# Output projection of the grouped attention: two fp32 products a unit in place of six fp16 ones

## Chip, cores and metric

One NeuronCore of a Trainium2 chip runs the whole program in one launch. The metric is the device time of one execution in microseconds (us). TensorE (PE, its weight loads PEld), VectorE (DVE), ScalarE (ACT), GpSimd (POOL) and SyncE (SP, which here only issues DMAs) run side by side and meet at semaphores.

## The reference

Four layers act on x of 4 x 256 tokens with 256 columns, each as x + layer(normalised x): a product in emulated fp8, a ternary-weight feed-forward layer ("FFN0" below), a quantised cross attention, and a block of grouped attention with a mixture of 16 experts behind it. The change lies in the grouped attention:

```python
h = _rms(x, ln_w)
q = (h @ wq).reshape(B, S, NHEADS, HEAD_DIM)     # 32 heads of 64
k = (h @ wk).reshape(B, S, KVHEADS, HEAD_DIM)    # 8 groups, 4 heads each
v = (h @ wv).reshape(B, S, KVHEADS, HEAD_DIM)
...
attn = softmax(causal scores)
o = jnp.einsum('bhqk,bkhd->bqhd', attn, v).reshape(B, S, NHEADS * HEAD_DIM)
x = x + o @ wo                                    # wo: 2048 x 256, float32
```

## The kernel before

All engines' programs are written out by hand, in order, with semaphores between them. Most products are made of fp16 halves: an fp32 operand is split into `hi` (cast to fp16) and `lo` (the rest, cast to fp16), and a product is hi·hi + hi·lo + lo·hi, three fp16 matmuls accumulated in PSUM. Weights are multiplied by WS = 64 ahead of the split.

**Weights.** While FFN0 runs, SP loads the attention's weights through two staging buffers in five steps (`FW = 5`: wq in two steps, wk with wv, wo in two). At FFN0 units 4, 6, 8, 10 and 12 (`FW_AT`) POOL writes the hi half of a step (line 709, 128x2048), and two units later VectorE writes the lo half (line 1272). FFN0 has 16 units: TensorE makes gate and up (L1682), ScalarE a silu (L885), VectorE the product h0 (L1264), ScalarE its hi half and its square (L876, L879), POOL its lo half (L703), TensorE the sums of squares (L1691, fp32 with one moving column). After eight units comes the down product (L1704), and then VectorE adds it to x (L1243).

**Attention.** A unit is one batch, one of 8 groups (4 heads) and one block of 128 tokens: 64 units, run in a software pipeline. In iteration i TensorE does, in this order: `a_turn(i-2)` (L1921, fp32 transposes of the normalised probabilities), `a_score(i)` (L1904 to L1906), token turns (L1882) and projections (L1737) of coming batches in most iterations of the first three batches and of some of the last, `a_values(i-2)` (L1938, fp32, 64 output columns a head, into PSUM bank 5) and `out_projection(i-3)` (L1954, into bank 6, accumulated over a batch). Even units have 128 keys, odd ones 256. ScalarE copies bank 5 to `ot_hi` (`output_hi`, L997), does the exponentials (L1006) and copies the second half of the turned probabilities (L991). VectorE copies the first half (L1440), takes reciprocals (L1444), writes `ot_lo` from bank 5 and `ot_hi` (`output_lo`, L1448), takes the maxima of the scores (L1433) and does the first part of the rotary embedding. `a_values` of the next unit and the out projection both wait for `a_o_read`, which `output_lo` counts up.

At the end, VectorE adds three batches of attention output to x (L1485) in iteration 64, and the last batch after the last out projection (L1455). Then follow the router and the experts.

Of the kernel before, what the change touches and what calls it, by code (L numbers as in the profile page):

```python
# [4 lines left out]
F32 = mybir.dt.float32  # L5
F16 = mybir.dt.float16
# [3 lines left out]
ALU = mybir.AluOpType  # L10
ACT = mybir.ActivationFunctionType
AX = mybir.AxisListType

P = 128
B, S, D = 4, 256, 256
TOKENS = B * S
T = TOKENS // P
KB = D // P
TB = S // P
# [16 lines left out]
PIECES = 3  # L36
# [9 lines left out]
AU = NG * TB  # L46
QF = NH * HD
OB = QF // P
NE = 16
TOP_K = 4  # L50
WS = 64.0
# [59 lines left out]
def build(nc, a, out):  # L111
    top = ExitStack()
    with top:
# [3 lines left out]
        def sem(name):  # L117
            return top.enter_context(nc.semaphore(name))
# [3 lines left out]
        xn = sb("xn", [P, T, D], F32)  # L122
# [100 lines left out]

        wq_hi = carver(16384, 18432)([KB, QF], F16)
        wq_lo = carver(18432, 20480)([KB, QF], F16)
        wo_hi = carver(14336, 16384)([OB, D], F16)
        wo_lo = carver(9216, 11264)([OB, D], F16)
        ckv = carver(20480, 22528)
        wkv_hi = ckv([2, KB, NG * HD], F16)
        wkv_lo = ckv([2, KB, NG * HD], F16)  # L230
# [22 lines left out]
        c3 = carver(0, 9216)  # L253
        qt = c3([NH, S], F16)
        kat = [c3([NG, S], F16) for _ in range(2)]
        kbt = [c3([NG, S], F16) for _ in range(2)]
        ot_hi = c3([4, 2, P], F16)
        ot_lo = c3([4, 2, P], F16)
        c4 = carver(11264, 14336)
        ap_ = [c4([GH, S], F32) for _ in range(3)]  # L260
        c5 = carver(28672, 37888)
# [171 lines left out]
        a_rec = sem("a_rec")  # L433
        a_o_read = sem("a_o_read")
        a_norm = sem("a_norm")
        ot_hi_ready = sem("ot_hi_ready")
        wo_out = sem("wo_out")
        x4_added = sem("x4_added")
        logits_out = sem("logits_out")
# [34 lines left out]

        block = top.enter_context(nc.Block())

        FW = 5
        FW_DMAS = [1, 1, 2, 1, 1]
        FW_AT = [4, 6, 8, 10, 12]
        FW_LAG = 2  # L480

        def bank_like(bank, dst):
# [49 lines left out]
        def stage_parts(a, i):  # L532
            st = stage[:, i % 2, :]
            if i < 2:
                return [(st, a["wq"].rearrange("(k p) h -> k p h", p=P)[i])]
            if i == 2:
                halves = st.rearrange("p (w k h) -> p w k h", w=2, k=KB)
                return [(halves[:, j, :, :], a[n].rearrange("(k p) h -> p k h", p=P)) for j, n in enumerate(("wk", "wv"))]
            o = (i - 3) * (OB // 2)
            return [(st.rearrange("p (o d) -> p o d", d=D),  # L540
                     a["wo"].rearrange("(o p) d -> p o d", p=P)[:, o:o + OB // 2, :])]

        def stage_target(i, hi):
            if i < 2:
                return (wq_hi if hi else wq_lo)[:, i, :]
            if i == 2:
                return (wkv_hi if hi else wkv_lo).rearrange("p w k h -> p (w k h)")
            o = (i - 3) * (OB // 2)
            return (wo_hi if hi else wo_lo)[:, o:o + OB // 2, :].rearrange("p o d -> p (o d)")

        def stage_wait(eng, i):
            eng.wait_ge(stage_loaded[i % 2], 16 * sum(FW_DMAS[i % 2:i + 1:2]))
# [25 lines left out]
        def _(sp):  # L578
# [22 lines left out]
            for i in range(FW):  # L601
                if i == 0:
                    sp.wait_ge(w0_cast, 2 * PIECES)
                if i >= 2:
                    sp.wait_ge(fw_ready, i - 1)
                for dst, src in stage_parts(a, i):
                    sp.dma_start(dst, src).then_inc(stage_loaded[i % 2], 16)
            sp.wait_ge(ffn0_added, CHUNKS)
            sp.dma_start(mask, a["mask"].rearrange("b (t p) l -> p b t l", p=P)).then_inc(xw_loaded, 16)
            sp.wait_ge(src_ready, 2)  # L610
# [224 lines left out]
        def _(act):  # L835
# [154 lines left out]
                    act.wait_ge(a_o, u - 1)  # L990
                nc.scalar.activation(apt[:, u % 2, 1, :], ps[:, 4, :], ACT.Copy).then_inc(a_pt2, 1)  # L991

            def output_hi(u):
                act.wait_ge(a_o, u + 1)
                if u >= 4:
                    act.wait_ge(wo_out, u - 3)
                nc.scalar.activation(ot_hi[:, u % 4, :, :].rearrange("p o q -> p (o q)"), ps[:, 5, 0:2 * P], ACT.Copy)\  # L997
                    .then_inc(ot_hi_ready, 1)

            def exponentials(u):  # L1000
                L = (u % TB + 1) * P
# [13 lines left out]
                token_hi(n)  # L1015
            for i in range(UNITS + 3):
                if i >= 3:
                    output_hi(i - 3)
                if 2 <= i < UNITS + 2 and i % 2:
                    pt_second(i - 2)  # L1020
                for n in sides_at(i - 1) if i else []:
                    token_hi(n)
                for r in turns_at(i - 1) if i else []:
                    if TURNS[r][4] == "act":
                        turned_tokens(r)
                if i < UNITS:
                    exponentials(i)
# [44 lines left out]
        def _(vec):  # L1072
# [370 lines left out]
                vec.wait_ge(a_exp, GH * (u + 1))  # L1443
                nc.vector.reciprocal(arec[:, u % 4, :], asum[:, u % 4, :]).then_inc(a_rec, 1)  # L1444

            def output_lo(u):
                vec.wait_ge(ot_hi_ready, u + 1)
                nc.vector.tensor_tensor(ot_lo[:, u % 4, :, :].rearrange("p o q -> p (o q)"), ps[:, 5, 0:2 * P],  # L1448
                                        ot_hi[:, u % 4, :, :].rearrange("p o q -> p (o q)"), ALU.subtract)\
                    .then_inc(a_o_read, 1)  # L1450

            def add_attention(b):
                vec.wait_ge(wo_out, (b + 1) * AU)
                for t in range(TB):
                    nc.vector.scalar_tensor_tensor(xn[:, b * TB + t, :], ps[:, 6, t * D:(t + 1) * D], 1.0 / WS,  # L1455
                                                   xn[:, b * TB + t, :], ALU.mult, ALU.add).then_inc(x4_added, 1)
                vec.wait_ge(x4_added, (b + 1) * TB)
                for t in range(TB):
                    stat(b * TB + t, xn)
# [7 lines left out]
            for i in range(UNITS + 3):  # L1467
                if 2 <= i < UNITS + 2:
                    pt_first(i - 2)
                if 1 <= i <= UNITS:  # L1470
                    row_reciprocal(i - 1)
                if i >= 3:
                    output_lo(i - 3)
                if i < UNITS:
                    score_max(i)
                if i > AU and i % AU == 3:
                    add_attention(i // AU - 1)
                for r in turns_at(i):
                    if TURNS[r][4] == "vec":
                        turned_tokens(r)  # L1480
                for n in sides_at(i):
                    if n in ROPES:
                        rope(n)
                if i == UNITS:
                    nc.vector.tensor_tensor(x[:, 0:T - TB, :], x[:, 0:T - TB, :], xn[:, 0:T - TB, :], ALU.add)  # L1485
# [143 lines left out]
        def _(pe):  # L1629
# [313 lines left out]
            def out_projection(u):  # L1943

                b, g, t = u // AU, u % AU // TB, u % TB
                pe.wait_ge(a_o_read, u + 1)
                if u % AU == 0 and b:
                    pe.wait_ge(x4_added, b * TB)
                for o in range(2):
                    hi, lo = ot_hi[:, u % 4, o, :], ot_lo[:, u % 4, o, :]  # L1950
                    for l, r in ((hi, wo_hi), (hi, wo_lo), (lo, wo_hi)):
                        first = u % AU == 0 and o == 0 and l is hi and r is wo_hi
                        final = u % AU == AU - 1 and o == 1 and l is lo
                        last = mm(ps[:, 6, t * D:(t + 1) * D], l, r[:, g * 2 + o, :], start=first, stop=final)  # L1954
                last.then_inc(wo_out, 1)

            for n in sides_at(-1):
# [181 lines left out]
```

## Time and profile before

| | us |
|---|---|
| median of 3 runs | 881.85 |
| range of the runs | 881.7 to 883.77 |
| the profiled execution | 883.15 |
| its span, first to last instruction | 881.3 |

| engine | busy us of the span | share |
|---|---|---|
| TensorE, matmul | 636.0 | 72% |
| TensorE, weight load | 454.9 | 52% |
| VectorE | 577.5 | 66% |
| ScalarE | 461.9 | 52% |
| GpSimd | 487.2 | 55% |

The shares are means over stages with different limits: FFN0 up to about 150 us, cross attention to about 340 us, grouped attention to about 662 us, experts after that. A matmul's record lasts longer than the distance to the next one, since matmuls overlap; the distance from start to start is the price in a series. A row calls line 1954 of the kernel L1954. In a chain of waits each row is start, length and what set the pace; "issue" is time in which the engine waited for nothing that the profile shows.

### The profile page before, as it was taken

The numbers are of one execution on the slowest core, as the hardware profiler recorded it, in microseconds if no ns is written. First come the engines' busy times: TensorE is split into PE (matmuls) and PEld (weight loads), VectorE is DVE, ScalarE is ACT, GpSimd is POOL, SyncE is SP. The second block draws the span as 40 slices with busy tenths as digits, with TensorE's granted clock in tenths as the row PEclk, the third lists the DMA queues.
The fourth block names the chain that finished last, engine by engine and source line by source line (L and its number), as shares of the span: only waits on it lengthen the run. The fifth ranks groups of instructions, "written<-read, shape, count | busy, mean of one in ns | idle before, by whom it ended". The sixth has DMA issues, their size and how long they took to land.

```text
span 881.3 us, 16838 instructions
## 1 busy us (share of the span) xinstructions
PE 636.0 (72%) x5889; PEld 454.9 (52%) x5889; DVE 577.5 (66%) x1427; ACT 461.9 (52%) x1245; POOL 487.2 (55%) x431
## 2 busy tenths in 40 slices
PE   0215996476787546799999999998872588888770
PEld 0103665355565434586777777777762255545440
DVE  5998668786887778565675677566557643433444
ACT  4713542284775513476667667666642155545550
POOL 1463763099999722474665676466333355655540
PEclk9998998698989968799999999999996599989995
DMA  9400121245766420000000000003009122222327
GB/s 284 157 1 0 53 92 48 72 125 182 223 188 200 160 102 7 1 2 2 1 2 1 2 1 2 1 2 141 5 1 366 51 75 81 83 86 77 79 68 244
DMA packets 39915, 71.99 MB, mean 82 GB/s; under 512 B 5024, under 2 KB 31392, under 8 KB 39328
## 3 DMA queue, kind: packets, MB, share of 16 engines
q1 hardware_dynamic: 35232, 58.03, 19.6%
q0 software_dynamic: 4608, 12.98, 5.1%
q8 instruction: 44, 0.72, 0.3%
q14 instruction: 31, 0.25, 0.1%
HBM read 49.96 MB, written 21.04 MB: 81 GB/s over the span
## 4 chain that ended last, share of the span: by engine, by line
PE 48%; DVE 18%; POOL 12%; issue 9%; ACT 5%; DMA 4%; another core or an unknown queue 2%; SPq 1%; POOLq 0%; DVEq 0%; ACTq 0%
PE ps L1737 8%; PE ps L2032 6%; PE ps L1954 5%; PE ps L1938 5%; PE ps L1921 4%; PE ps L2055 3%; PE ps L1882 2%; POOL arena L743 2%; PE ps L1704 2%; PE ps L1906 2%; PE ps L1904 2%; PE ps L1664 2%; POOL arena L739 2%; PE ps L1682 1%
## 5 line engine op out<-in xcount | busy, mean ns | idle before, releaser
L788 POOL TENSOR_TENSOR arena<-arena,tiny 128x512 f32<-128x512 f32 x64 | 93.9, 1468 | 87.3 <-DVE tiny L1444 87.3
L1006 ACT ACTIVATE arena<-ps,tiny 128x128 f32<-128x128 f32 (+1 forms) x256 | 104.3, 420 | 48.7 <-DVE tiny L1433 48.4
L1440 DVE COPY arena<-ps 128x512 f32<-128x512 f32 x64 | 44.3, 692 | 84.0 <-PE ps L1921 84.0
L2032 PE MATMUL ps<-arena 128*128 (+1 forms) x288 | 77.3, 409 | 4.2 <-issue 4.0
L821 POOL DMA_INDIRECT y_store<-arena x48 | 47.6, 991 | 55.6 <-DVE arena L1606 49.2
L1737 PE MATMUL ps<-arena,xt_hi 128*128 128x512 f16 (+1 forms) x224 | 64.5, 373 | 3.6 <-DVE xt_lo L1226 3.0
L815 POOL DMA_INDIRECT arena<-h_store,arena x48 | 47.1, 982 | 33.6 <-DVE arena L1566 19.2
L1580 DVE SCALAR_TENSOR_TENSOR ps<-ps,arena 128x256 f32<-128x256 f32 x48 | 20.8, 433 | 68.0 <-ACT arena L1061 42.5
L1938 PE MATMUL ps<-arena 128*64 128x128 f32 x768 | 56.5, 282 | 8.3 <-DVE arena L1448 8.3
L1433 DVE TENSOR_REDUCE tiny<-ps 128x4 f32<-128x512 f32 x64 | 60.9, 952 | 1.2 <-PE ps L1906 0.9
L782 POOL TENSOR_TENSOR arena<-arena 128x512 f32<-128x512 f32 x34 | 43.2, 1270 | 31.3 <-DVE arena L1415 31.3
L1904 PE MATMUL ps<-arena 128*128 128x128 f16 (+1 forms) x256 | 58.5, 247 | 0.2 <-ACT arena L985 0.2
L1906 PE MATMUL ps<-arena 128*128 128x128 f16 (+1 forms) x256 | 58.5, 247 | 0.0
L922 ACT ACTIVATE arena<-arena 128x256 f32<-128x256 f32 x128 | 54.6, 507 | 2.8 <-DVE arena L1339 2.4
L1954 PE MATMUL ps<-arena 128*128 128x256 f16 x384 | 53.0, 274 | 2.0 <-DVE xn L1455 1.8
L1938 PEld LDWEIGHTS ps<-arena 128*64 128x64 f32 x768 | 41.2, 137 | 24.5 <-issue 12.9
L776 POOL TENSOR_TENSOR arena<-arena 128x512 f16<-128x512 f32 x36 | 41.7, 1158 | 21.2 <-ACT arena L975 11.8
L1921 PE MATMUL ps<-ident,arena 128*128 128x128 f32 x384 | 53.0, 274 | 0.4 <-POOL arena L788 0.4
L1006 ACT ACTIVATION_READ_ACCUMULATOR arena<-ps,tiny 128x1 f32 x256 | 52.1, 204 | 0.0
L1905 PE MATMUL ps<-causal,ident_bf 128*128 128x128 bf16 x256 | 51.7, 220 | 0.0
L1044 ACT ACTIVATE arena<-ps 128x512 f16<-128x512 f16 x48 | 28.7, 597 | 34.5 <-PE ps L2009 28.3
L1339 DVE CUSTOM_DVE_ANT_0 arena<-ps,arena 128x256 f32<-128x256 f32 x128 | 46.7, 420 | 0.0
(294 smaller groups left out, 1837.0 us busy)
## 6 DMA issues: line engine op xcount, KB each, us to landing
e_store<-arena SPq DMA_DIRECT2D x16, 768.0 KB, 4.2
arena<-e_store SPq DMA_DIRECT2D x16, 768.0 KB, 7.3
xn<-w_dram SPq DMA_DIRECT2D x24, 256.0 KB, 4.6
work<-w_dram SPq DMA_DIRECT2D x24, 256.0 KB, 4.7
arena<-w_gate_up_t_dram SPq DMA_DIRECT2D x2, 1024.0 KB, 8.9
arena<-wq_dram SPq DMA_DIRECT2D x2, 1024.0 KB, 8.4
arena<-wo_dram SPq DMA_DIRECT2D x2, 1024.0 KB, 5.5
work<-y_store SPq DMA_DIRECT2D x4, 512.0 KB, 6.6
```

The lines of the kernel that those rows point to most:

```text
L788: nc.gpsimd.tensor_tensor(p, p, arec[:, u % 4, :].unsqueeze(2).broadcast_to([P, GH, L]), ALU.mult)\
L922: nc.scalar.activation(xp[:, i % 2, h, :], masked[:, i % 2, h, :], ACT.Exp, bias=xnm[:, i % 4, h:h + 1], scale=-1.0).then_inc(x_exp, 1)
L1006: nc.scalar.activation(ap_[u % 3][:, h, 0:L], head_scores(u, h), ACT.Exp, bias=anm[:, u % 4, h:h + 1], accum_out=asum[:, u % 4, h:h + 1]). ...
L1433: nc.vector.tensor_reduce(anm[:, u % 4, :].rearrange("p (m h) -> p m h", m=u % TB + 1), scores, AX.X, ALU.max, negate=True).then_inc(a_max, 1)
L1737: last = mm(dst, l, r, start=(n == 0), stop=(n == 3 * len(pairs) - 1))
L1904: mm(dst, q, kat[b % 2][:, g, 0:L], start=True, stop=False)
L1905: mm(dst[:, t * P:L], ident_bf[:, :], causal[:, :], start=False, stop=False)
L1906: last = mm(dst, q, kbt[b % 2][:, g, 0:L], start=False, stop=True)
L1921: last = nc.tensor.transpose(ps[:, 3 + k, h * P:(h + 1) * P], ap_[u % 3][:, h, k * P:(k + 1) * P], ident[:, :])
L1938: last = mm(ps[half * HD:(half + 1) * HD, 5, pair * P:(pair + 1) * P], av[b % 2][:, k, g * HD:(g + 1) * HD], apt[:, u % 2, k, h * P:(h + 1 ...
L1954: last = mm(ps[:, 6, t * D:(t + 1) * D], l, r[:, g * 2 + o, :], start=first, stop=final)
L2032: last = mm(ps[:, 2 + i % 2, :], xg[:, i % 2, x_half * KB + k, :], weights(hidden_weights(slot, w_half, k), i), start=(n == 0), stop=(n == 5))
```

## The change

The out projection takes the attention output and wo as fp32. ScalarE's copy of bank 5 writes an fp32 tile `ot` and counts `a_o_read` up itself; VectorE's `output_lo` is gone. TensorE does two fp32 matmuls a unit (128x128 stationary, 128x256 moving) in place of six fp16 ones. The two staged steps of wo, with their POOL and VectorE work, are gone; SP loads wo straight into place once the FFN0 weights are ready (`w0_ready`), and TensorE waits for it once, ahead of the first out projection. wo is no longer multiplied by 64, so the last factor of the addition is 1.

```diff
-        wo_hi = carver(14336, 16384)([OB, D], F16)
-        wo_lo = carver(9216, 11264)([OB, D], F16)
+        wo32 = [carver(at, at + 2048)([OB // 2, D], F32) for at in (9216, 14336)]
...
-        ot_hi = c3([4, 2, P], F16)
-        ot_lo = c3([4, 2, P], F16)
+        ot = c3([4, 2, P], F32)
...
-        FW = 5
-        FW_DMAS = [1, 1, 2, 1, 1]
-        FW_AT = [4, 6, 8, 10, 12]
+        FW = 3
+        FW_DMAS = [1, 1, 2]
+        FW_AT = [4, 6, 8]
...
                 for dst, src in stage_parts(a, i):
                     sp.dma_start(dst, src).then_inc(stage_loaded[i % 2], 16)
+            sp.wait_ge(w0_ready, PIECES)
+            for i, dst in enumerate(wo32):
+                rows = a["wo"].rearrange("(o p) d -> p o d", p=P)[:, i * (OB // 2):(i + 1) * (OB // 2), :]
+                sp.dma_start(dst, rows).then_inc(mats_loaded, 16)
             sp.wait_ge(ffn0_added, CHUNKS)
...
-            def output_hi(u):
+            def output(u):
                 act.wait_ge(a_o, u + 1)
                 if u >= 4:
                     act.wait_ge(wo_out, u - 3)
-                nc.scalar.activation(ot_hi[:, u % 4, :, :].rearrange("p o q -> p (o q)"), ps[:, 5, 0:2 * P], ACT.Copy)\
-                    .then_inc(ot_hi_ready, 1)
+                nc.scalar.activation(ot[:, u % 4, :, :].rearrange("p o q -> p (o q)"), ps[:, 5, 0:2 * P], ACT.Copy)\
+                    .then_inc(a_o_read, 1)
...
-            def output_lo(u):
-                vec.wait_ge(ot_hi_ready, u + 1)
-                nc.vector.tensor_tensor(ot_lo[:, u % 4, :, :].rearrange("p o q -> p (o q)"), ps[:, 5, 0:2 * P],
-                                        ot_hi[:, u % 4, :, :].rearrange("p o q -> p (o q)"), ALU.subtract)\
-                    .then_inc(a_o_read, 1)
...
-                    nc.vector.scalar_tensor_tensor(xn[:, b * TB + t, :], ps[:, 6, t * D:(t + 1) * D], 1.0 / WS,
+                    nc.vector.scalar_tensor_tensor(xn[:, b * TB + t, :], ps[:, 6, t * D:(t + 1) * D], 1.0,
...
-                if i >= 3:
-                    output_lo(i - 3)
...
                 pe.wait_ge(a_o_read, u + 1)
...
+                if u == 0:
+                    pe.wait_ge(mats_loaded, 80)
                 for o in range(2):
-                    hi, lo = ot_hi[:, u % 4, o, :], ot_lo[:, u % 4, o, :]
-                    for l, r in ((hi, wo_hi), (hi, wo_lo), (lo, wo_hi)):
-                        first = u % AU == 0 and o == 0 and l is hi and r is wo_hi
-                        final = u % AU == AU - 1 and o == 1 and l is lo
-                        last = mm(ps[:, 6, t * D:(t + 1) * D], l, r[:, g * 2 + o, :], start=first, stop=final)
+                    last = mm(ps[:, 6, t * D:(t + 1) * D], ot[:, u % 4, o, :], wo32[g // 4][:, g % 4 * 2 + o, :],
+                              start=(u % AU == 0 and o == 0), stop=(u % AU == AU - 1 and o == 1))
                 last.then_inc(wo_out, 1)
```

## Rows read from the trace of the kernel before

**Rows 1.** Busy time by stretch: TensorE, its loads, VectorE, ScalarE, GpSimd, clock, DMA.

```profile
372.00:606.00 234.00, 221.26 (x2300) 170.98 (x2298) 153.57 (x313) 160.57 (x528) 145.32 (x111) 1.00 0.01 2
```

**Rows 2.** Out projection (L1954) alone by stretch: TensorE, loads, clock, DMA.

```profile
372.00:612.00 240.00, 41.40 (x300) 25.27 (x300) 1.00 0.02 6
```

**Rows 3.** TensorE's waits from 352 to 662 us: total, times, longest.

```profile
PE ps L1882 <- issue: 10.3, 9, 1.2
PE ps L1938 <- DVE arena L1448: 8.3, 11, 1.6
```

**Rows 4.** Chain of waits from 392 to 399 us: start, length, what.

```profile
394.94 0.76 PE ps L1954 x6
395.70 0.44 PE ps L1921 x4
396.81 1.18 issue
```

**Rows 5.** TensorE's groups by form: shapes, count, busy us, mean ns, idle before.

```profile
L1938 PE MATMUL ps<-arena 128*64 128x128 f32 x768 | 56.5, 282 | 8.3 <-DVE arena L1448 8.3
L1921 PE MATMUL ps<-ident,arena 128*128 128x128 f32 x384 | 53.0, 274 | 0.4 <-POOL arena L788 0.4
L1954 PE MATMUL ps<-arena 128*128 128x256 f16 x384 | 53.0, 274 | 2.0 <-DVE xn L1455 1.8 <-DVE arena L1448 0.2
L1906 PE MATMUL ps<-arena 128*128 128x128 f16 x128 | 23.6, 222 | 0.0
L1691 PE MATMUL ps<-ones_col,arena 128*128 128x1 f32 x128 | 16.3, 248 | 2.7 <-ACT arena L879 2.7
```

**Rows 6.** TensorE's timeline in FFN0: start, length, instruction.

```profile
92.15 0.95 PE L1691 MATMUL ps<-ones_col,arena 128*128 128x1 f32 x8
92.96 0.38 PE L1682 MATMUL ps<-xt_hi,arena 128*128 128x512 f16 x1
93.17 0.38 PE L1682 MATMUL ps<-xt_lo,arena 128*128 128x512 f16 x1
```

**Rows 7.** Matmul records of single lines, ns: shortest, median, longest.

```profile
L1954 PE MATMUL ps<-arena x384: 269/273/283, 377.7 to 660.4; 128*128 128x256 f16 x192
L1832 PE MATMUL ps<-ident,arena x32: 272/273/328, 215.7 to 301.2; 128*128 128x128 f32 x32
```

**Rows 8.** Chain of waits in the last units of the attention.

```profile
614.55 0.28 ACT arena L997
614.86 0.43 DVE arena L1448
615.29 0.14 issue
615.43 0.66 PE ps L1938 x8
```

**Rows 9.** Chain of waits where the attention ends.

```profile
653.57 3.15 DVE x L1485
657.32 0.34 DVE arena L1448
659.34 0.44 DVE arena L1448
```

**Rows 10.** Timeline of the end of FFN0, all engines.

```profile
130.88 3.23 DVE L1272 SCALAR_TENSOR_TENSOR arena<-arena 128x2048 f16<-128x2048 f32 x1 [0.64 <-POOL arena L709]
131.46 0.60 ACT L885 ACTIVATE arena<-ps 128x512 f32<-128x512 f32 x1 [0.90 <-PE ps L1682]
134.04 0.68 DVE L1264 TENSOR_TENSOR arena<-ps,arena 128x512 f32<-128x512 f32 x1
135.95 1.87 PE L1691 MATMUL ps<-ones_col,arena 128*128 128x1 f32 x8 [1.76 <-ACT arena L879]
137.68 9.35 PE L1704 MATMUL ps<-arena,work 128*128 128x256 bf16 x64
145.04 0.88 DVE L1243 SCALAR_TENSOR_TENSOR x<-ps,inv,x 128x256 f32<-128x256 f32 x2 [1.14 <-POOL inv L714]
147.06 0.88 DVE L1243 SCALAR_TENSOR_TENSOR x<-ps,inv,x 128x256 f32<-128x256 f32 x2 [1.15 <-PE ps L1704]
```

More of the change, by code:

```diff
@@ L435, in build @@
         a_norm = sem("a_norm")
-        ot_hi_ready = sem("ot_hi_ready")
         wo_out = sem("wo_out")
@@ L535, in stage_parts @@
                 return [(st, a["wq"].rearrange("(k p) h -> k p h", p=P)[i])]
[L536 to L541, printed above, removed]
+            halves = st.rearrange("p (w k h) -> p w k h", w=2, k=KB)
+            return [(halves[:, j, :, :], a[n].rearrange("(k p) h -> p k h", p=P)) for j, n in enumerate(("wk", "wv"))]
         def stage_target(i, hi):
@@ L545, in stage_target @@
                 return (wq_hi if hi else wq_lo)[:, i, :]
[L546 to L549, printed above, removed]
+            return (wkv_hi if hi else wkv_lo).rearrange("p w k h -> p (w k h)")
         def stage_wait(eng, i):
@@ L1017, in _ @@
                 if i >= 3:
-                    output_hi(i - 3)
+                    output(i - 3)
                 if 2 <= i < UNITS + 2 and i % 2:
```

## The prediction

> **What bounds the kernel now.** I read busy time by stretch first, then TensorE's waits, then the chain of waits inside the attention. From 372 to 606 us TensorE is busy 221.26 of 234 us at a granted clock of 1.00, while VectorE, ScalarE and GpSimd stand at 154, 161 and 145 us [rows 1]: this stretch is TensorE's own, and what its instructions grow by, the kernel grows by. Out projections stand there in full: 300 of the 384 records, six a unit, start before 612 us, 50 of 64 units [rows 2]. TensorE's idle time there is small and of one kind, nine waits of some 1.14 us (10.3 us) before a token turn [rows 3]; in the chain one stands at 396.81 behind the scores [rows 4]. After 612 us no projection fills TensorE, and it waits for VectorE's L1448 instead (8.3 us in 11 waits) [rows 3]: there the chain runs ScalarE L997, VectorE L1448, a hop of 0.14, TensorE's values [rows 8]. In FFN0 the chain of waits passes through the staged weight splits of wo, which I read in the timeline [rows 10].
>
> **The price of an fp32 product.** The trace has no full-width fp32 product of 256 columns; I build one from its neighbours. First, how many records a product makes: L1691 issues 16 units x 4 = 64 products and leaves 128 records; L1938 issues 32 x 4 + 32 x 8 = 384 and leaves 768; the 384 transposes of L1921 leave 384 [rows 5]. So a product is two records, a transpose one. Second, how long a record streams: an fp32 record with 128 moving columns lasts 274 ns, exactly as an fp16 record with 256 (L1954), where an fp16 record with 128 lasts 222 (L1906) [rows 5]; and four such transposes take 0.44 us in the chain, 0.109 each [rows 4]. So a record streams its columns twice, a product four times. Two records of 256 columns then each cost what an fp16 record of 512 does, from start to start 93.17 - 92.96 = 0.21 us, by the eight of a unit 0.2155 [rows 6]. Four of them: 0.862 us a unit. The six fp16 records cost 0.109 each (the 0.76 of the chain is six of these and 0.1 of the switch from the values' half-width tiles), together 0.655 [rows 4]. That is +0.207 a unit.
>
> Third, the first record behind that switch. Its weights can't be loaded under the record before: L1954's longest record, 283, is that one, 10 over the median; for fp32 weights of 128 columns the nearest such row is L1832, 328 against 273, 55 over [rows 7]. That is +0.045, so a unit costs +0.25. The loads of the other three hide: loads and matmuls of full-width fp32 weights alternate at 0.109 in the transposes [rows 4], and where nothing streams over them at 0.95 / 8, some 0.11, the price of the load itself (L1691, one column) [rows 6], half of the 0.2155 that now lies over each. Bounds for the unknown product: below, it streams only once and its load sets the price, 4 x 0.11 = 0.44, a gain of 0.2 a unit; above, every record pays stream and load, 4 x 0.327 = 1.31, a loss of 0.65. I take 0.862 and 0.045, since three forms of fp32 record agree on the double stream.
>
> The Trainium skill (page "TensorE: Matmul & The Clock Gate", section "LDWEIGHTS (loading the stationary operand)") puts a load at columns divided by 1.2 GHz, which is 107 ns here, where the row shows 55 exposed. By the page a unit would cost an estimated +0.30 and the whole sum would be some 2.4 us higher.
>
> **The main stretch.** 50 units x 0.25 = +12.6 us. Not all arrives: each of the nine waits before a token turn [rows 3] hangs on a chain that starts where the scores end and runs over VectorE's maximum, ScalarE's exponentials and its copy, with one out projection beside it on TensorE (394.94 in the cited one) [rows 4]. A longer out projection eats into the wait: 9 x 0.25 = 2.3, and three small waits of 0.12 of the same kind 0.36. VectorE's L1448 stands ahead of the maximum there, but the maximum waits for the scores of TensorE, which end no earlier, so its removal gives nothing here. Sum: +10.0.
>
> **The tail and the end.** After 612 us the chain comes back every 7.7 us, five times up to 653 us, always with L997, L1448 and the hop [rows 8]. ScalarE's copy now signals itself: 0.43 + 0.02 of L1448 goes, the hop stays, -0.45 a time; each turn of the chain holds one out projection, +0.25; the other one lies under the exponentials. 5 x (0.25 - 0.45) = -1.0. At the end VectorE's long addition L1485 starts 0.45 earlier, since it stood behind an L1448; a second L1448 of 0.34 after it, between the turned probabilities and the last values, goes too [rows 9]: -0.8. The last L1448 (0.44) goes as well [rows 9], but the last two out projections now stand back to back and fill that place with 2 x 0.9 us: +0.1. Sum: -1.7.
>
> **FFN0.** Two POOL splits (L709) and two VectorE splits (L1272) go. The first pair lies beside TensorE's gate and up of unit 14, which waits for other work: nothing. The second holds VectorE at 130.88 for 3.23 us; the silu of the last unit is out at 131.46 + 0.60 = 132.06, but h0 starts at 134.04 [rows 10]. Without the split it starts at 132.1: 1.95 earlier. The last burst of sums of squares took 1.87, twice the 0.95 of others [rows 6, 10], the lower of the clock's levels; if it finds the upper one, the down product starts 2.7 earlier. Its 64 matmuls take 9.35 because part runs at the lower level [rows 10]; at 0.109 each they would take 7.0. If the low stretch stays where it was in time, more of the product falls into it and 1.6 remains. If it does not come, TensorE is done early and VectorE's additions set the end: their first pair starts 1.95 earlier, the second follows it directly instead of at 147.06 [rows 10], 3.1 together. I take -2.3.
>
> **What costs nothing.** wo's two loads move on SP's queue: behind wk and wv they now wait for `w0_ready` instead of two splits. POOL's first split waits for the same semaphore and has gone by 97 us, so nothing queued behind them (the mask, which waits for FFN0's end) is held. They are needed at 377.7 [rows 7], over 200 us later; that wait of TensorE has no one behind it then. ScalarE's copy writes fp32 in place of fp16 with the same 128x256 read; were it 0.1 slower, it would show in the five tail turns alone, +0.5. VectorE gains 64 x 0.4 us of free time that no one in the main stretch waits for.
>
> **Sum.** +10.0 - 1.7 - 2.3 = +6.0 us. The profiled execution took 883.15, so it would take 889.1; it stood 1.3 over the median of the runs, 881.85, and against that the forecast is 887.9. A change under 0.3%, 2.6 us, could not be told from none.
>
> **Rivals.**
> (a) The fp32 record streams once and the load sets its price, 0.44 a unit. For it: loads of 0.11 and streams of 0.109 coincide for 128 columns, so the price of a transpose alone doesn't part them; against it: the records' lengths and the half-width values [rows 5]. It decides where a unit falls under 0.65. Then 50 x -0.2 = -10, the nine waits grow by 1.8, tail and end give 4.3, FFN0 2.3: 867.
> (b) Every record pays its load. In the trace the transposes speak against it [rows 4]. Then 50 x 0.65 = 32.5, less 6 in the waits, tail and end +0.7, FFN0 -2.3: +25, 907.
> The Trainium skill (same page, section "The mechanism" of Part 3) says that weight loads overlap with running matmuls only where the row groups differ; by that rule (b) would hold. The transposes, full-width one after the other, run at 0.109 with loads of about that price, so this trace does not bear it out.
> (c) TensorE's idle 12.7 us of the main stretch [rows 1] takes up the whole growth. It would need waits next to most out projections; there are nine. Then 0 - 1.7 - 2.3: 877.9, faster.
> (d) The exposed load is as cheap as for fp16 and FFN0 keeps the upper clock level: 50 x 0.207 - 2.2 - 1.9 - 3.9, so +2.3: 884.1, within 0.3%.
>
> **Chances.** Forecast 0.80, own range 884.6 to 890.5 (FFN0 from -1.6 to -3.1, a unit from 0.207 to 0.28, the waits eating none or all they can); (a) 0.05, (b) 0.03, (c) 0.04, (d) 0.08. Range: from 883.0, which takes in (d), to 891.0; (a), (b) and (c) stay outside with 0.12, and some of the forecast's own edge. Slower by over 0.3%: forecast and (b), 0.83. Within: (d), 0.08. Faster: (a) and (c), 0.09.
>
> **What would show it.** The out projection's line should have 256 records of about 380 ns, 0.216 apart, the first of a unit near 435, and the stretch from its first record to 612 should be some 10 us longer with TensorE busier; (a) would show records 0.11 apart. The nine waits should shrink to about 0.9 each. No wait for L1448 is left; the tail's turn should take 7.5 in place of 7.7. The last h0 of FFN0 should follow its silu at once. The prediction is wrong if a unit's four records take under 0.7 or over 1.1 us, or if FFN0 gives over 5.

## The result, and the profile after

The changed kernel took 892.8 us (median) against 882.43 for the kernel before in the same runs: a ratio of 1.012 with a 95% interval from 1.0102 to 1.0137. The forecast was 887.9, the range 883.0 to 891.0. It became slower, as forecast, by 10.4 us in place of 6. The profiled execution has a span of 891.1 us against 881.3, so 9.8 more.

In the changed kernel's own numbering the lines move: the turn L1921 is L1907, the values L1938 are L1924, the out projection L1954 is L1938, the token turns L1882 are L1868, POOL's normalisation L788 is L782, the reciprocal L1444 is L1438, VectorE's copy L1440 is L1434, the copy of bank 5 L997 is L991, the addition L1485 is L1471, the last addition L1455 is L1443.

First the main stretch, as in [rows 1]: start and end, length, busy time of TensorE, its loads, VectorE, ScalarE, POOL, then clock and DMA.

```profile
372.00:606.00 234.00, 224.91 (x2115) 173.14 (x2114) 130.32 (x251) 154.14 (x512) 139.64 (x107) 1.00 0.01 2
```

TensorE is busier (224.91 against 221.26 us), VectorE has the 23 us less that `output_lo` took. The records of the out projection, to be read beside [rows 7] (shortest, median and longest, ns):

```profile
L1938 PEld LDWEIGHTS ps<-arena x256: 186/190/190, 374.8 to 670.0; 128*128 128x128 f32 x128
L1938 PE MATMUL ps<-arena x256: 379/379/483, 374.8 to 670.2; 128*128 128x256 f32 x128
```

256 records with a median of 379 ns: two records a product, as forecast. The longest, 483, is the first of a unit, 104 over the median where I had put 55. The load that lies open there lasts 190 ns. In the chain of waits the price of a unit stands in one row, as in [rows 4]:

```profile
393.25 1.06 PE ps L1938 x4
394.31 0.44 PE ps L1907 x4
...
395.42 0.88 issue
```

1.06 in place of 0.76: +0.30 a unit. TensorE's waits from 340 to 680 us (total, times, longest), as in [rows 3]:

```profile
PE ps L1868 <- issue: 7.7, 9, 0.9
...
PE ps L1907 <- POOL arena L782: 2.6, 4, 1.5
PE ps L1924 <- ACT arena L991: 2.5, 4, 1.1
```

The nine waits have shrunk from 10.3 to 7.7, the wait for `output_lo` is gone, and two new ones stand in its place: for POOL's normalisation and for ScalarE's copy of bank 5. Three small waits have gone as well. One in the kernel before, and the same place in the changed kernel:

```profile
408.09 0.12 issue
408.21 0.61 PE ps L1882 x8
```

```profile
407.00 0.45 PE ps L1868 x8
```

From the end of the scores to the end of these token turns it was 0.73 us and is 0.45, so nearly all of the 0.30 of that unit is taken up. The chain of waits in the last units shows what now sets their pace; it answers to [rows 8].

```profile
623.71 1.90 POOL arena L782
...
631.71 1.90 POOL arena L782
...
639.36 1.90 POOL arena L782
641.31 1.09 PE ps L1907 x8
...
643.50 1.02 PE ps L1924 x16
644.52 1.06 PE ps L1938 x4
645.58 0.45 PE ps L1907 x4
646.06 0.69 DVE arena L1434
646.76 0.19 DVE tiny L1438
...
647.01 1.90 POOL arena L782
...
662.32 3.33 POOL arena L782
665.69 1.10 PE ps L1907 x8
...
668.66 1.94 PE ps L1938 x8
```

From one normalisation to the next it is 8.00, then 7.65 and 7.65 us, the 7.7 of the kernel before and not the 7.5 of the forecast. The last normalisation takes 3.33 where the others take 1.90. Last, the end of FFN0 in the timeline, as in [rows 10]:

```profile
131.94 0.60 ACT L879 ACTIVATE arena<-ps 128x512 f32<-128x512 f32 x1 [0.90 <-PE ps L1668]
...
132.57 0.69 DVE L1258 TENSOR_TENSOR arena<-ps,arena 128x512 f32<-128x512 f32 x1 [1.84 <-ACT arena L879]
...
135.58 8.81 PE L1690 MATMUL ps<-arena,work 128*128 128x256 bf16 x64
...
143.82 1.66 DVE L1237 SCALAR_TENSOR_TENSOR x<-ps,inv,x 128x256 f32<-128x256 f32 x4 [1.13 <-POOL inv L708]
```

The last h0 follows its silu at once (132.54, 132.57), and the additions stand together. The granted clock moved too: 0.77 from 130 to 145 us in the kernel before, 0.89 in the changed one.

Four marks cut every profile of this study into the same stretches; all are first or last starts of one line: FFN0's last addition (L1243 before), the first turn (L1921), the last rotary embedding (L1415, the end of the main stretch), the last addition of attention output (L1455).

| kernel | FFN0's last addition at | to the first turn | main stretch | last units and end |
|---|---|---|---|---|
| before | 147.5 | 218.5 | 243.0 | 52.0 |
| changed | 145.0 | 218.1 | 254.1 | 53.8 |
| e1_no_lo | 146.6 | 218.5 | 242.9 | 54.5 |
| e2_splits_back | 146.6 | 218.5 | 254.1 | 53.7 |
| e3_order | 142.5 | 218.3 | 255.5 | 53.5 |
| e4_late_add | 142.4 | 218.9 | 254.1 | 52.3 |
| e5_before_late_add | 145.5 | 217.5 | 243.0 | 51.7 |
| e6_norm_half | 144.2 | 218.2 | 254.0 | 50.9 |
| e8_four_products | 146.3 | 219.6 | 237.1 | 53.8 |
| e9_late_splits | 146.2 | 219.9 | 244.2 | 52.0 |
| e10_wo_split_later | 142.2 | 222.1 | 242.9 | 52.1 |
| e11_all_fp16 | 142.1 | 221.2 | 243.0 | 50.6 |
| e12_all_fp32 | 142.3 | 218.7 | 254.1 | 50.6 |
| e14_all_fp16_b | 142.4 | 221.0 | 244.1 | 50.7 |

So the 9.8 us are: FFN0 -2.5, up to the first turn -0.4, the main stretch +11.1, the last units and the end +1.8, behind it -0.2.

### The profile page after: what moved, and what is told of

Same layout as the page of the kernel before. It is cut to its first block, busy times and chain, and to the rows that moved or that the text cites. A ratio compares the mean times of both kernels' runs of the same rounds, so it can differ in the third digit from the quotient of the medians.

```text
span 891.1 us, 16513 instructions
## 1 busy us (share of the span) xinstructions
PE 650.2 (73%) x5761; PEld 464.3 (52%) x5761; DVE 550.5 (62%) x1361; ACT 459.1 (52%) x1245; POOL 481.0 (54%) x429
## 4 chain that ended last, share of the span: by engine, by line
PE 50%; DVE 18%; POOL 13%; issue 9%; ACT 4%; DMA 3%; another core or an unknown queue 2%; SPq 1%; POOLq 0%; ACTq 0%; DVEq 0%
PE ps L1723 8%; PE ps L1938 7%; PE ps L2017 6%; PE ps L1924 5%; PE ps L1907 5%; PE ps L2040 2%; PE ps L1868 2%; PE ps L1668 2%; PE ps L1892 2%; PE ps L1890 2%; POOL arena L737 2%; POOL arena L733 2%; PE ps L1650 2%; POOL arena L782 2%
## 5 line engine op out<-in xcount | busy, mean ns | idle before, releaser
L782 POOL TENSOR_TENSOR arena<-arena,tiny 128x512 f32<-128x512 f32 x64 | 95.2, 1488 | 102.7 <-DVE tiny L1438 102.7
L1434 DVE COPY arena<-ps 128x512 f32<-128x512 f32 x64 | 44.3, 692 | 105.4 <-PE ps L1907 105.4
L2017 PE MATMUL ps<-arena 128*128 (+1 forms) x288 | 73.4, 392 | 4.6 <-issue 4.4
L1938 PE MATMUL ps<-arena 128*128 128x256 f32 x256 | 72.0, 404 | 1.8 <-DVE xn L1443 1.8
L1427 DVE TENSOR_REDUCE tiny<-ps 128x4 f32<-128x512 f32 x64 | 60.5, 946 | 10.9 <-PE ps L1892 10.9
L1924 PE MATMUL ps<-arena 128*64 128x128 f32 x768 | 56.5, 282 | 3.5 <-ACT arena L991 2.5
L1907 PE MATMUL ps<-ident,arena 128*128 128x128 f32 x384 | 53.1, 275 | 2.9 <-POOL arena L782 2.6
L1000 ACT ACTIVATION_READ_ACCUMULATOR arena<-ps,tiny 128x1 f32 x256 | 52.1, 204 | 0.0
L1938 PEld LDWEIGHTS ps<-arena 128*128 128x128 f32 x256 | 43.4, 189 | 16.1 <-issue 12.7
L1891 PE MATMUL ps<-causal,ident_bf 128*128 128x128 bf16 x256 | 51.7, 220 | 0.0
L1907 PEld LDWEIGHTS ps<-ident,arena 128*128 128x128 f32 x384 | 45.6, 142 | 11.5 <-POOL arena L782 5.5
L1924 PEld LDWEIGHTS ps<-arena 128*64 128x64 f32 x768 | 41.0, 137 | 19.6 <-issue 12.1
```

The costliest lines, as they stand in the source:

```text
L782: nc.gpsimd.tensor_tensor(p, p, arec[:, u % 4, :].unsqueeze(2).broadcast_to([P, GH, L]), ALU.mult)\
L1000: nc.scalar.activation(ap_[u % 3][:, h, 0:L], head_scores(u, h), ACT.Exp, bias=anm[:, u % 4, h:h + 1], accum_out=asum[:, u % 4, h:h + 1]). ...
L1427: nc.vector.tensor_reduce(anm[:, u % 4, :].rearrange("p (m h) -> p m h", m=u % TB + 1), scores, AX.X, ALU.max, negate=True).then_inc(a_max, 1)
L1891: mm(dst[:, t * P:L], ident_bf[:, :], causal[:, :], start=False, stop=False)
L1907: last = nc.tensor.transpose(ps[:, 3 + k, h * P:(h + 1) * P], ap_[u % 3][:, h, k * P:(k + 1) * P], ident[:, :])
L1924: last = mm(ps[half * HD:(half + 1) * HD, 5, pair * P:(pair + 1) * P], av[b % 2][:, k, g * HD:(g + 1) * HD], apt[:, u % 2, k, h * P:(h + 1 ...
```

## The experiments

My theory: the unit costs 0.30, since the first fp32 load lies open with 104 ns; the hop that was taken out of the last units was worth nothing, since a second loop set their pace already; and the end became longer because VectorE's addition and POOL's last normalisation now meet in the other order. The rival is the prediction's own chain: -0.45 for each turn of the last units and -0.8 at the end. Each result stands beside runs of the kernel before on the same chip; their medians lie between 881.3 and 885.5 us, so ratios are compared.

**e1: the hop alone.**

```diff
-                    .then_inc(ot_hi_ready, 1)
+                    .then_inc(a_o_read, 1)
...
-                if i >= 3:
-                    output_lo(i - 3)
...
-                    for l, r in ((hi, wo_hi), (hi, wo_lo), (lo, wo_hi)):
+                    for n, r in enumerate((wo_hi, wo_lo, wo_lo)):
...
-                        last = mm(ps[:, 6, t * D:(t + 1) * D], l, r[:, g * 2 + o, :], start=first, stop=final)
+                        last = mm(ps[:, 6, t * D:(t + 1) * D], hi, r[:, g * 2 + o, :], start=first, stop=final)
```

> The kernel before with VectorE's subtraction (output_lo) taken out alone: ScalarE's copy of bank 5 counts up a_o_read itself, the six fp16 products stay, the third of each pair being hi x wo_lo once more, so that lo x wo_hi is left out of the result. It prices the removed hop by itself. The prediction's terms: five turns of the tail at -0.45 and -0.8 at the end, about -3.1, so near 879.3 against 882.4. My theory now: the tail of the kernel before already goes at the pace of a second loop (POOL's normalisation, turn, scores, maximum, exponentials, reciprocal) of 7.65 us in which the subtraction does not stand; then the period of the last units stays 7.6 to 7.7, the main stretch stays within 0.5 us, and the whole comes out within 1 us of 882.4.

882.86 against 882.28 us, ratio 1.0014 (0.9993 to 1.0035): nothing, or a little loss. The chain of waits says why:

```profile
644.58 1.90 POOL arena L786
...
646.52 1.09 PE ps L1911 x8
...
648.75 1.24 DVE tiny L1431
...
650.38 1.57 ACT arena L1004 x7
...
651.97 0.19 DVE tiny L1442
...
652.23 3.33 POOL arena L786
...
657.48 1.98 PE ps L1928 x16
```

Normalisation, turn, scores, VectorE's maximum (L1431), ScalarE's exponentials, reciprocal, normalisation: 644.58 to 652.23 is 7.65 us, and neither the hop nor the values nor the out projection stand in it. The kernel before had two loops of one length, and its chain showed only the one through the hop. At the end the hop's removal even costs: the normalisation is 3.33 long here as well, 1.4 more than the others. The last stretch is 54.5 in place of 52.0, and about 1 us of that came with the clock: it was granted at 0.50 from 658 to 662 us, and the last values (L1928) took 1.98 in place of 1.11. Both the kernel before and the changed kernel kept 1.00 up to their last addition.

**e4 and e5: the addition one iteration later**, in the changed kernel and in the kernel before.

```diff
-                if i == UNITS:
+                if i == UNITS + 1:
                     nc.vector.tensor_tensor(x[:, 0:T - TB, :], x[:, 0:T - TB, :], xn[:, 0:T - TB, :], ALU.add)
```

> The changed kernel with the addition of three batches (VectorE, 1.73 us) moved one iteration back, behind the turn of the last unit's probabilities. My theory: at the end the addition and POOL's normalisation of the last unit run side by side and the normalisation takes 3.33 us where it takes 1.89 alone; apart, the end is 1.4 to 2 us shorter, near 891. Rival (the normalisation is long for another reason, or the addition then delays the sum behind the last out projection as much): 892.8.

> The kernel before with VectorE's addition of three batches moved one iteration back, as e4_late_add did to the changed kernel. My theory: in the kernel before the subtraction holds VectorE long enough that POOL's last normalisation starts first and keeps its 1.89 us, and the addition bears the meeting (3.15 in place of 1.73), of which only 0.3 to 0.4 shows behind it; so the gain here is 0.4 us, near 882.0, against 1.4 where the order of arrival was the other way. Rival (the move is worth the same in either kernel): 1.4 and more, 881 and below.

e4: ratio 1.010 (1.0074 to 1.0127) where the changed kernel has 1.012; the last stretch falls from 53.8 to 52.3. e5: 0.9991 (0.998 to 1.0001); 52.0 to 51.7. Both stretches are as the theory had it. The ratios alone do not part theory from rival in either run: e4's interval overlaps that of the changed kernel, and e5's holds both 0.4 and 1.4 us. The stretches and the rows do; in e5 the normalisation takes 1.89 and the addition 1.75. The kernel before, first POOL's row and then VectorE's (its addition is in [rows 9] too):

```profile
653.21 1.89 POOL L788 TENSOR_TENSOR arena<-arena,tiny 128x1024 f32<-128x1024 f32 x1 [2.68 <-DVE tiny L1444]
```

```profile
653.57 3.15 DVE L1485 TENSOR_TENSOR x<-x,xn 128x1536 f32<-128x1536 f32 x1
```

The changed kernel, POOL and VectorE:

```profile
662.32 3.31 POOL L782 TENSOR_TENSOR arena<-arena,tiny 128x1024 f32<-128x1024 f32 x1 [2.68 <-DVE tiny L1438]
```

```profile
662.16 1.73 DVE L1471 TENSOR_TENSOR x<-x,xn 128x1536 f32<-128x1536 f32 x1
```

e4:

```profile
660.53 1.89 POOL L782 TENSOR_TENSOR arena<-arena,tiny 128x1024 f32<-128x1024 f32 x1 [2.69 <-DVE tiny L1438]
...
664.21 1.75 DVE L1471 TENSOR_TENSOR x<-x,xn 128x1536 f32<-128x1536 f32 x1
```

The one that starts first keeps its time, and the other ends about when the two would end one after the other (662.16 + 1.73 + 1.89 = 665.78; it ended at 665.63). In the kernel before an `output_lo` of 0.42 held VectorE until POOL had started; the change took it away, the addition came first, and the cost went from the engine with time to spare to the one on the chain. Not all work of the two that overlaps pays. That `output_lo`, which reads PSUM and SBUF, ran from 653.23 beside POOL's 1.89, and its 0.42 lies within the 0.39 to 0.43 of all 64; and from 372 to 606 us the two engines' busy times add up to 299 us [rows 1], more than the 234 of the stretch.

The Trainium skill (page "SBUF — State Buffer", section "SBUF: two separate sides") says that VectorE and GpSimd share one pair of ports as an exclusive lock; of a GpSimd operation and a VectorE operation with two SBUF inputs, or in a two-port mode, whichever starts first holds it for the whole instruction. The trace agrees for the addition, whose two inputs lie in SBUF: 3.15 and 1.89 in one order, 1.73 and 3.31 in the other.

**e6: half of the normalisation.**

```diff
-                L = (u % TB + 1) * P
+                L = (u % TB + 1) * P if u < 52 else P
```

> The changed kernel with POOL's normalisation of odd units from unit 52 on done for the first 128 of 256 keys only; the second half of the probabilities of these units is left undivided. My theory: both loops of the last units go through this normalisation (1.90 of a period of 7.65); with 0.95 the period falls until TensorE's own 7.10 of work holds it, to about 7.15, so 2.5 us over five periods, and at the end the normalisation beside the addition is 1 to 2 us shorter: 3.5 to 4.5 in all, 888 to 889.5 against 892.8. Rival (the period is TensorE's or ScalarE's already and the normalisation waits within it): the period stays 7.6 to 7.7 and only the end is shorter, 891 to 892.

Ratio 1.0075 (1.0058 to 1.0092), 0.45% under the changed kernel's, about 4 us; the last stretch 50.9 in place of 53.8, and 2.9 is under the 3.5 to 4.5 of the theory. The normalisation is out of the chain, but a third loop holds the units:

```profile
641.35 1.24 DVE tiny L1427
...
642.98 1.56 ACT arena L1000 x7
644.53 0.28 ACT arena L991
...
644.95 0.66 PE ps L1924 x8
645.61 1.06 PE ps L1938 x4
646.67 0.87 PE ps L1907 x8
...
648.68 1.24 DVE tiny L1427
```

7.33 us from maximum to maximum: exponentials, ScalarE's copy of bank 5 behind them, values, out projection, turn, scores. I had expected 7.15, TensorE's own work. So a third loop of 7.33 lies beside the 7.65 in the last units, and shortening what holds the 7.65 gives at most 0.3 a turn.

**e2: the splits put back.**

```diff
-        FW = 3
+        FW = 5
...
+        split_place = [carver(at, at + 2048)([2, 2048], F16) for at in (9216, 14336)]
...
-            sp.wait_ge(w0_ready, PIECES)
+            sp.wait_ge(fw_ready, FW)
```

> The changed kernel with the two splits of wo put back into FFN0 (POOL's hi and VectorE's lo, 128x2048 each, written where the fp32 wo is loaded afterwards); the out projection stays as changed. It prices the FFN0 part alone. My theory: the last eight units of FFN0 pay again for both, the first turn of the grouped attention starts near 366.0 in place of 363.1, and the whole is 2.9 us longer than the changed kernel, near 895.7. Rival (the 2.9 us came from something else, as the loads of wo or chance): 892.8.

895.03 us, ratio 1.0141 (1.0113 to 1.0168). That is 0.2%, 1.9 us, over the changed kernel's ratio, and the two intervals leave room for the 2.9. FFN0's last addition starts at 146.6, and the other stretches are those of the changed kernel. The profiles with both splits in FFN0 have that mark between 145.5 and 147.5 (before, e1, e2, e5, e8), those without between 142.3 and 145.0 (changed, e3, e4, e6, e12), on the means 146.5 and 143.3. So FFN0 gives about 3.2 us, in single profiles between 0.5 and 5.2. The granted clock from 130 to 145 us goes with it: 0.77 to 0.79 in the first five, 0.89 to 1.00 in the others. How much of the 3.2 is VectorE's time and how much the clock, these runs do not part.

**e3: another order on TensorE.**

```diff
+                early = i >= 3 and (i - 3) % AU
+                if early:
+                    out_projection(i - 3)
                 if 2 <= i < UNITS + 2:
                     a_values(i - 2)
-                if i >= 3:
+                if i >= 3 and not early:
                     out_projection(i - 3)
```

> The changed kernel with TensorE's out projection issued ahead of the values of the unit behind it, but for a batch's first unit. My theory: the first record of a unit's out projection is long (483 ns against 379) since its weight load lies open where TensorE goes over from the 64-column value products to a 128x128 weight; ahead of the values it follows other full-width products, its first record is 379 as the others, and what is open instead is at most the values' own load, by the fp32 transposes some 55 ns. Expected -0.05 x 50 units or more, -2 to -5 us against the changed kernel: 888 to 891. Rival (the load of a new fp32 weight is open wherever its series starts, or the values lose as much as the out projection wins): 892 to 893, first record still 480.

892.86 us, ratio 1.0129 (1.0105 to 1.0153): the theory's gain did not come. The chain of waits:

```profile
426.85 0.86 PE ps L1938 x4
427.71 0.59 PE ps L1924 x8
428.30 1.02 PE ps L1907 x8
430.42 0.45 PE ps L1868 x8
430.86 0.92 PE ps L1938 x4
```

The out projection falls from 1.06 to 0.86 behind a projection and 0.92 behind a token turn: the open load does depend on what ran before it. But the turn, now behind the values, goes from 0.87 to 1.02. An odd unit's two terms give 1.88 in place of 1.93. And the waits before token turns (340 to 680 us) are more than in the changed kernel:

```profile
PE ps L1868 <- issue: 9.6, 12, 0.9
```

Three more, 1.9 us in all, so that the main stretch is 1.4 us longer. The price of leaving the values' 64-column weights is paid by whichever full-width fp32 work comes next; the reason given for 483 ns stands, the way round it does not.

**e8: the price with the other sign**, shown against e1.

```diff
-                    for n, r in enumerate((wo_hi, wo_lo, wo_lo)):
+                    for n, r in enumerate((wo_hi, wo_lo)):
```

> As e1_no_lo, and the third product of each pair left out too: four fp16 products a unit, lo x wo_hi left out of the result. It takes two records of 0.109, so 0.218, from a unit of the out projection where the change added 0.30, and asks whether the price of a unit in the main stretch goes to the end with either sign. My theory: the main stretch is 50 x 0.218 = 10.9 shorter less what some eleven waits of token turns take back (0.218 each, 2.4), so 8.5, the last units stay at 7.65 a pair (0), the end about 0.4 shorter than in e1_no_lo: 873.5 to 874.5. Rival (TensorE's stretch is no longer what sets the pace once it is shorter, the idle time grows by as much): 880 to 883.

Ratio 0.9945 (0.993 to 0.996), 5.1 us faster where 8 to 9 were expected. The main stretch is 5.8 shorter than in e1, of 10.9. Where the rest is: the waits before token turns took 3.0, and the attention began at a lower granted clock, which by the starts of the units' turns cost 1.0. About 1 us is left over that I can't place by a row. e8's row of the waits (340 to 680 us), which is 10.3 in 9 times in e1:

```profile
PE ps L1872 <- issue: 13.3, 12, 1.4
```

The stretch from 366 to 376 us, its last columns but two the clock, in e8 and then in e1:

```profile
366.00:376.00 10.00, 7.27 (x45) 4.85 (x46) 3.91 (x9) 4.72 (x18) 6.14 (x5) 0.66 0.00 0
```

```profile
366.00:376.00 10.00, 7.27 (x64) 4.88 (x63) 4.68 (x10) 5.09 (x17) 6.46 (x6) 0.83 0.00 0
```

At 0.66 against 0.83 the same 7.27 us of busy TensorE carry 45 records in place of 64.

So a price that lies in every unit goes to the end with either sign, at a quarter to a half less than its sum: here 5.8 of 10.9, in the change 11.1 of 49 x 0.30 = 14.7.

**e9, e10, e14: FFN0's gain without the fp32 products.** e9 leaves wo's hi halves to POOL and gives it the subtraction (`pool_split`) behind the last unit of FFN0; e10 takes wo's split out of FFN0, with the fp32 halves staged in `stage[1]` and in the place of the gate and up weights, and VectorE's lo half in `wo_lo_half`; e11 adds the two edits at the end (`HALVED` are the odd units from 53 on; e12 is both on the changed kernel), e14 moves one split again.

```diff
 e9
+                if u == U0 - 1:
+                    pool_split(FW - 1)
...
+            pool_split(FW - 2)
             root_layernorm(2)
 e10
+            for i in (4, 3):
...
+                nc.scalar.activation(stage_target(i, True), wo_raw[i - 3], ACT.Copy, scale=WS).then_inc(wo_hi_ready, 1)
...
             def cross_q(b):
+                if b < 2:
+                    wo_lo_half(4 - b)
 e11, beside the edit of e5
+                if u in HALVED:
+                    p = ap_[u % 3][:, :, 0:P]
+                    nc.gpsimd.tensor_tensor(p, p, arec[:, u % 4, :].unsqueeze(2).broadcast_to([P, GH, P]), ALU.mult)\
+                        .then_inc(a_norm_first, 1)
 e14
-                if b < 2:
-                    wo_lo_half(4 - b)
+                if b == 0:
+                    wo_lo_half(4)
...
             rms_scale(4)
+            wo_lo_half(3)
             split_lo(3, ln_w)
```

> The kernel before, out projection untouched, with the lo halves of wo's two staged steps taken off VectorE's last eight units of FFN0: ScalarE multiplies the staged step by 64 in place and POOL subtracts, both behind the last unit, where POOL is idle (136.6 to 144.0 and 145.0 to 150.2 in the kernel before). If the gain of the FFN0 part is VectorE's time between its products, it is to be had without the fp32 products: 2.5 to 4 us, 878.5 to 880. Rival (POOL's hi halves, which stay, or POOL's longer work behind the last unit take it back): 881.5 to 883.

Ratio 0.9995 (0.9979 to 1.0011): no gain. POOL and VectorE behind the last unit of FFN0, from two timelines of e9:

```profile
133.77 4.07 POOL L704 TENSOR_TENSOR arena<-arena 128x2048 f16<-128x2048 f32 x1 [1.07 <-ACT arena L886]
```

```profile
132.99 5.53 DVE L1132 TENSOR_SCALAR arena<-arena,wrecip 128x256 f32<-128x256 f32 x6
```

Six small operations of VectorE (1.67 together in the kernel of e2) take 5.53 beside POOL's 4.07: an idle engine is not free when the work put on it meets the other one.

> The kernel before with the six fp16 products, and wo's split moved out of FFN0 altogether, to where the engines that do it are idle and meet nobody: ScalarE writes the hi halves behind FFN0 (idle from 137.4 to 148.7 in the kernel before), VectorE the lo halves in the gaps ahead of the cross attention's query products (2.6 and 2.4 us of idle time, at 170.6 and 197.5 in the kernel before); POOL has no part in it. In e9_late_splits POOL's subtraction met VectorE's work behind the last unit (one 0.35 operation of VectorE took 4.2 us) and took the gain back. My theory: with both out of the way FFN0 ends 2.5 to 4 us sooner and nothing later is moved: 0.3 to 0.45% below the kernel before of the same call. Rival (the gaps are not free, or the FFN0 gain needs more than VectorE's time): within 1 us of it.

Ratio 0.9977 (0.9959 to 0.9996), 1.9 us faster than before. FFN0's last addition is at 142.2, 5.3 earlier, but the stretch behind it is 3.6 longer: the second half on VectorE, 2.60 from 192.22, met POOL's cutting of the experts' weights, 5.02 from 192.76 where others took 3.1. That is 1.9 of the 3.6.

> As e10_wo_split_later, with two edits at the end more: the addition of three batches one iteration later, as in e5_before_late_add, and POOL's normalisation of odd units from unit 53 on in two halves of 128 keys each, all of it done, with TensorE's turn of the first half waiting for the first half alone. My theory: both loops of the last units lose some 0.5 of 7.65 until the third one (ScalarE's copy behind the exponentials) holds them at 7.3, as e6_norm_half showed: 1.5 to 2.1 us, and the end 0.4 to 1; with e10's part 4.5 to 6.5 us below the kernel before of the same call. Rival (the halves start later, or a second operation of POOL costs as much as it saves): no more than e10 and 0.5.

Ratio 0.9982 (0.9967 to 0.9997). Its last stretch is 50.6 in place of 52.0, as the theory had it, but the median does not fall below e10's, and the 4.5 to 6.5 us of the theory did not come; between the two of them the runs tell nothing.

> As e11_all_fp16, with VectorE's second lo half moved once more. In e10_wo_split_later it met POOL's cutting of the experts' weights, which fills POOL in that stretch (59 of 60 us from 200 to 260 in the kernel before): POOL's subtraction at 192.8 took 5.02 in place of 3.1, and the cross attention lost 2.5 to 3.6 of the 4.4 us that FFN0 had gained. Here it stands at 331.4 to 333.4, where VectorE waits 2.0 (2.1 to its next product) and POOL has nothing to do. My theory: the cross attention keeps FFN0's gain, 1.9 to 3.5 us more than e11: 3.5 to 5.5 us (0.4 to 0.6%) below the kernel before of the same call. Rival (the cross attention goes at POOL's pace and takes the gain whatever VectorE does): as e11, 1.7 us below it.

876.21 against 881.3 us, ratio 0.9942 (0.9923 to 0.9961), 5.1 us: this version beats both kernels, with six fp16 products and all of the work done. Its profiled execution took 879.3, 3 us over that median, and shows less: the main stretch there, 244.1, began at a granted clock of 0.70 (363 to 372 us; the kernel before 0.94). VectorE's half, 2.27 us from 327.6, met no one. The 221.0 us up to the first turn look like e11's 221.2, but they are made otherwise. POOL's row behind the cross attention (rstd, L681) starts 178.1 us after FFN0's last addition, as in the kernel before (178.3, L674) and not as in e11 (180.8), so FFN0's gain is kept up to there. From it to the first turn it is 42.9 us in place of 40.2, at a granted clock of 0.74 from 320 to 366 us where the kernel before has 0.81. The median's 5.1 fits this, but the profile does not show it whole.

> The changed kernel with the same two edits at the end (late addition, normalisation in halves). It asks whether the loss of the change at the end can be had back while the fp32 products stay: tail 1.5 to 2, end 1.4 to 2.5 less, so 888.5 to 890 where the kernel before is at 882.4, still 0.7% or more above it, since the 11 us of the main stretch stay. Rival (what the tail gives is lost at the end again): 891 to 892.8.

887.22 us, ratio 1.0067 (1.005 to 1.0085): the end of the changed kernel can be had back (50.6 in place of 53.8), the main stretch stays at 254.1.

## Why the prediction was wrong, by its steps

- **Two records a product, each streaming twice: right.** 256 records of 379 ns; behind a projection, where no load lies open, four take 0.86 (e3), the 0.862 of the forecast. Rivals (a) and (b) fell; so did (c), as the main stretch grew by 11.1, and (d), as the load lay open with 104 ns.
- **The exposed load: the wrong size.** 104 ns, not 55, so 0.30 a unit in place of 0.25. I took L1832's row [rows 7], a transpose, whose load record is 141 ns; a product's fp32 load takes 190. The Trainium skill's rule that the prediction weighed against that row (page "TensorE: Matmul & The Clock Gate", section "LDWEIGHTS (loading the stationary operand)") makes an estimated 107 ns of a load of 128 columns. What lies open in the trace after, 104, is near that; the load's record, 190, is not. Worth +2.5 over 50 units.
- **What the waits take: right for the nine, too little for the small ones.** The nine waits went to 0.86 each, as said, 2.6 us. By the starts of the turns, 49 out projections lie between the first turn and that of unit 50, just ahead of the end of the main stretch; 37 of these units come out 0.30 longer, which is the 11.1, and twelve no longer at all. Nine of the twelve have the long wait. The other three have the small one: I put 0.12 each, its row of idle time, but the token turns behind it also took 0.61 in place of 0.45, so 0.28 each was there to take. The main stretch came to +11.1 where the forecast has +10.0.
- **The last units: wrong.** -1.0 forecast. The step that failed reads "the chain comes back every 7.7 us ... always with L997, L1448 and the hop", and takes each hop's 0.45 as won. A second loop of 7.65 without the hop ran beside it (e1), and the first of the last units of the changed kernel go at TensorE's pace, 8.00 from one normalisation to the next. By the by-unit starts of the turns +0.9.
- **The end: wrong.** -0.7 forecast, +0.9 measured. "L1485 starts 0.45 earlier" was right, and that was the loss: the addition now starts ahead of POOL's normalisation and makes it 1.4 longer (e4, e12). [rows 9] held a hint: the addition takes 3.15 there, and 1.75 where POOL has nothing to do beside it (e4).
- **FFN0: right in mechanism, a little small.** -2.3 forecast, -2.5 in the profile, about -3.2 on the means; the last h0 follows its silu. The forecast lay between -1.6 and -3.1 by what the clock would do; it was granted at 0.89 in place of 0.77 (130 to 145 us), and its share is not shown.

Together: main stretch 1.1, last units 1.9, end 1.6 above the forecast, 4.6; FFN0, the stretch behind it and what follows the attention 0.8 below. That is the distance from 6 to 9.8.

## What to carry to other kernels

A chain of waits shows one loop; before a hop in it is counted as won, look for a second loop of the same length that doesn't hold it (here from the normalisation over the scores back to it), and give the hop no more than the difference. Work that leaves an engine also moves what stands behind it: ask beside what it will now start, above all on VectorE and GpSimd, where of two long operations on SBUF the later one waited for the earlier. A price in every unit of TensorE's own stretch reaches the end for the most part, and the first weight load behind a change of tile width belongs to it with what lies open for its own kind (104 ns of a load record of 190 for an fp32 product here).

## What the runs showed of the hardware

- VectorE's and POOL's operations that have all their large operands in SBUF went one after the other in the meetings read here: 1.89 became 3.31, 1.73 became 3.15, six operations of 1.67 took 5.53. An `output_lo` that reads PSUM kept its 0.42 beside POOL.
- How much of an fp32 product's weight load lies open depends on what ran before: about 104 ns behind the values' 64-column weights, 0.06 us behind fp16 turns, none behind the 512-column projections; 0.15 us went over to the transposes when they took that place.
